# The second routing: one round per sequence of 1024 tokens, all engine programs written out, ranks' prefix on TensorE

**Trace summary.** How to read it: one execution, slowest core, us unless ns; L and a number is a source line. 1 busy time by engine, 2 the same in 40 slices (tenths; PEclk the granted TensorE clock), 3 DMA queues, 4 the chain that set the end, 5 groups by cost and what they waited for, 6 DMA issues and landing times. The chain is left out here.

```text
span 2145.9 us, 59131 instructions
## 1 busy us (share of the span) xinstructions
PE 1684.0 (78%) x18513; PEld 1200.2 (56%) x18513; DVE 1458.5 (68%) x3940; ACT 1200.3 (56%) x2321; POOL 1444.5 (67%) x1151
## 2 busy tenths in 40 slices
PE   7978999999999999986762998477777775101997
PEld 3424777767677777745652887244444443000997
DVE  5757888888888888846874443388888786710553
ACT  4636888888888888875650554134444444021443
POOL 0005999999999999993775333788888874065565
PEclk9978999999999999996555999699999897555999
DMA  4753222222222222212332333300000000132332
GB/s 153 249 191 113 63 69 67 72 63 68 69 64 71 66 67 72 64 60 89 107 110 87 127 123 123 108 20 20 20 20 20 18 14 4 41 125 91 92 103 61
DMA packets 158120, 169.68 MB, mean 79 GB/s; under 512 B 39521, under 2 KB 124392, under 8 KB 157960
## 3 DMA queue, kind: packets, MB, share of 16 engines
q1 hardware_dynamic: 143128, 137.02, 20.7%
q0 software_dynamic: 13824, 29.43, 4.3%
q10 hardware_dynamic: 1008, 0.92, 0.1%
HBM read 93.57 MB, written 73.97 MB: 78 GB/s over the span
## 5 line engine op out<-in xcount | busy, mean ns | idle before, releaser
L776 DVE TENSOR_REDUCE halfmax<-p_m 128x1 f32<-128x512 f32 x1024 | 634.4, 677 | 124.8 <-PE p_m L644 124.3
L763 ACT ACTIVATE probs<-p_s,ESCALE 128x512 f32<-128x512 f32 x1024 | 635.1, 689 | 26.2 <-PE p_s L674 12.5
L674 PE MATMUL p_s<-qa,ka 98*32 98x512 f16 x4096 | 496.4, 383 | 10.6 <-DMA qa<-max_lo 7.9
L644 PE MATMUL p_m<-ka,qa 96*32 96x512 f16 x4096 | 483.0, 390 | 12.9 <-DMA vh<-v 12.1
L593 POOL TENSOR_TENSOR sum_p<-sum_p,probs 128x1024 f32<-128x1024 f32 x192 | 456.3, 2377 | 11.0
L681 PE MATMUL p_o<-probs,vh 128*32 128x256 f32 x4096 | 365.7, 380 | 0.3 <-ACT probs L763 0.3
L1659 PE MATMUL ln_p_cum<-ln_kv,c_tri 128*128 128x512 f32 (+1 forms) x384 | 168.0, 582 | 89.7 <-POOL ln_kv L1603 89.7
L644 PEld LDWEIGHTS p_m<-ka,qa 96*32 96x32 f16 x4096 | 160.3, 97 | 114.9 <-DVE halfmax L776 31.8
L1316 ACT ACTIVATE e_h<-e_p_h,e_w 128x256 f32<-128x256 f32 x316 | 126.1, 473 | 172.5 <-PE e_p_h L1295 172.3
L674 PEld LDWEIGHTS p_s<-qa,ka 98*32 98x32 f16 x4096 | 173.9, 96 | 81.0 <-ACT probs L763 12.9
L681 PEld LDWEIGHTS p_o<-probs,vh 128*32 128x32 f32 x4096 | 187.9, 111 | 43.8 <-ACT probs L763 1.0
(11 more groups left out here) (300 smaller groups left out, 2874.3 us busy)
## 6 DMA issues: line engine op xcount, KB each, us to landing
e_xb<-xs SPq DMA_DIRECT2D x40, 257.0 KB, 2.7
e_xb<-xs SPq DMA_DIRECT2D x78, 128.0 KB, 2.0
ys<-e_y SPq DMA_DIRECT2D x78, 128.0 KB, 1.9
v<-pj_v SPq DMA_DIRECT2D x8, 1024.0 KB, 5.0
qa<-q SPq DMA_DIRECT2D x64, 128.0 KB, 2.8
ka<-k SPq DMA_DIRECT2D x64, 128.0 KB, 2.7
vh<-v SPq DMA_DIRECT2D x64, 128.0 KB, 2.2
o<-ot SPq DMA_DIRECT2D x64, 128.0 KB
```

The source lines that it names most:

```text
L644: mm = nc.tensor.matmul(max_bank(s, n)[j * DH0:(j + 1) * DH0, :], qa[s][0:KA, (n // 2) * P + j * DH0:(n // 2) * P + (j + 1) * DH0], ka[s][ ...
L674: mm = nc.tensor.matmul(score_bank(s, k, h)[j * DH0:(j + 1) * DH0, :], ka[s][:, cols], qa[s][:, q], start=True, stop=True, tile_position=( ...
L763: nc.scalar.activation(probs[k][:, h * HALF:(h + 1) * HALF], score_bank(s, k, h)[:, :], ACT.Exp, scale=ESCALE[:, 0:1]).then_inc(probs_d, 1)
L776: nc.vector.reduce_max(halfmax[s % 2][:, n // 2, n % 2:n % 2 + 1], max_bank(s, n)[:, :], AX.X).then_inc(max_read, 1)
```

**Timings so far.**

- time, median of 3 runs: 2150.32 us (2149.63 to 2151.22)
- profiled execution: time, span of its trace: 2147.66 us, 2145.9 us
- busy share of the span: PE, DVE, ACT, POOL: 78%, 68%, 56%, 67%
- 1040 to 1060 us, within the routing: busy us of 20: PE, DVE, ACT, POOL: 15.73, 16.64, 12.59, 15.11
- the same stretch: granted clock of TensorE, DMA share: 0.59, 0.31

**Computes.**

```python
# 8 sequences of 1024 tokens, D = 128
x = x + attn0(layernorm(x))            # 8 heads of 32, softmax
h = layernorm(x)                       # the part below: the routing, 14 experts, top 2
probs = softmax(h @ gate_w.T)
top2_p, top2_i = top_k(probs, 2)
w = top2_p / maximum(top2_p.sum(-1, keepdims=True), 1e-10)
all_out = gelu(h @ w1 + b1) @ w2 + b2  # per expert; each token needs only its two
x = x + clip(h + w[0] * out[i0] + w[1] * out[i1], -100, 100)
x = x + linear_attn1(layernorm(x))     # 16 heads of 8, causal
x = x + ffn1(layernorm(x))             # top-1 of 8 experts, capacity 1280
```

**Change tried.**

`route2` now works in 8 rounds of 8 tiles (one sequence each), all of them written out instead of a loop. Within a round TensorE, ScalarE and VectorE take most steps for 8 tiles at once; attention, transposes and copies stay in halves of 4 tiles with two PSUM buffers each. ScalarE normalises straight into XN, from where the indirect DMAs read; the copies to XN and the four `xn` buffers go. The prefix over tiles moves from VectorE (`seen`) to TensorE: one matmul of the identity with `base`, one of the triangle with `both`, and one of all ones for each of the 8 tiles, all into one accumulation of up to 9 x 14 columns, the last 14 of which are the next `base`. The two best are taken from the unnormalised exponentials; all divisions are made once, in `gates`, ahead of the last round's slots. The slots stay in f32 until GpSimd copies a round's 16 columns to integers, and the tables no longer convert them back. Attention output is loaded into four buffers instead of two. The order of a round's steps on VectorE and TensorE is in the diff.

```diff
-        R = 4
-        xn = [sb(f"xn{s}", [P, G, D]) for s in range(R)]
-        slot = [sb(f"slot{s}", [P, G * 2], I32) for s in range(R)]
...
+        ST = KT
+        oT = oT + [sb(f"oT{i}", [P, 2, GT]) for i in range(2, 4)]
+        slot = [sb(f"slot{i}", [P, ST * 2], I32) for i in range(2)]
...
+            for n in range(2, GROUPS):
+                b, i = n // 2, n % 2
+                if n >= 4:
+                    apart(sp, y_d, n - 3, passed)
                 for cc in range(2):
-                    b = g[0] * (R // 2) + g[1] // 2
-                    sp.dma_start(oT[i][:, cc, :], o0[bass.ds(b * H0 + cc * 4, 4), :, i * GT:(i + 1) * GT]
-                                 .rearrange("h d t -> (h d) t")).then_inc(oT_in[i], 16)
-
-            groups(sp, lambda g: load(g) if exists(g) and not (isinstance(number(g), int) and number(g) < 2) else None)
-            sp.wait_ge(zeros_d, 3)
+                    sp.dma_start(oT[n % 4][:, cc, :], o0[b * H0 + cc * 4:b * H0 + cc * 4 + 4, :, i * GT:(i + 1) * GT]
+                                 .rearrange("h d t -> (h d) t")).then_inc(oT_in[n % 4], 16)
+            sp.wait_ge(zeros_d, 1)
...
+            def ranks(b):
+                pe.wait_ge(hot_d, b + 1)
+                pe.wait_ge(set_d, 2)
+                from_first(pe, pos_read, b)
+                from_first(pe, base_d, b)
+                nc.tensor.matmul(pos_ps, c["ident"][:, :], base[:, :].unsqueeze(1).broadcast_to([P, ST + 1, E0]),
+                                 start=True, stop=False, skip_group_check=True)
+                nc.tensor.matmul(pos_ps[:, 0:ST, :], c["stri"][:, :], both[:, :, :], start=False, stop=False, skip_group_check=True)
+                for t in range(ST):
+                    mm = nc.tensor.matmul(pos_ps[:, t + 1:ST + 1, :], c["ones"][:, :], both[:, t:t + 1, :].broadcast_to([P, ST - t, E0]),
+                                          start=False, stop=(t == ST - 1), skip_group_check=True)
+                mm.then_inc(pos_d, 1)
+
+            for b in range(2):
+                for i in range(2):
+                    attention(b, i)
+            for b in range(B):
+                for i in range(2):
+                    turn(b, i)
+                for i in range(2):
+                    logits(b, i)
+                if b + 2 < B:
+                    attention(b + 2, 0)
+                ranks(b)
+                if b + 2 < B:
+                    attention(b + 2, 1)
...
+            def copy_turned(b, i):
+                act.wait_ge(pxT_d, 2 * b + i + 1)
+                from_first(act, gate_d, 2 * b + i - 1)
+                nc.scalar.copy(xT[i][:, :], p_xT[i][:, :]).then_inc(xT_d, 1)
+
+            def exponentials(b):
+                act.wait_ge(shift_d, b + 1)
+                nc.scalar.activation(prob[:, :, :], prob[:, :, :], ACT.Exp).then_inc(exp_d, 1)
+
+            def keep_bests(b):
+                act.wait_ge(choice, 2 * b + 2)
+                nc.scalar.copy(GATE[:, b * ST * 2:(b + 1) * ST * 2].rearrange("p (t k) -> p t k", k=2), best[:, :, 0:2]).then_inc(gates_d, 1)
+
+            roots(0)
+            for i in range(2):
+                normalise(0, i)
+            for b in range(B):
+                for i in range(2):
+                    copy_turned(b, i)
+                exponentials(b)
+                if b + 1 < B:
+                    roots(b + 1)
+                    for i in range(2):
+                        normalise(b + 1, i)
+                keep_bests(b)
...
+            def best_two(b):
+                dve.wait_ge(exp_d, b + 1)
+                from_first(dve, gates_d, b)
+                for t in range(ST):
                     last = nc.vector.max(best[:, t, :], prob[:, t, :])
...
+                last.then_inc(best_d, 1)
+
+            def mark_experts(b):
+                dve.wait_ge(best_d, 2 * b + 1)
+                for k in range(2):
+                    last = nc.vector.scalar_tensor_tensor(out=hot[:, k, :, :], in0=at[:, :, k].unsqueeze(2).broadcast_to([P, ST, E0]), scalar=1.0,
+                                                          in1=c["iota"][:, 0:E0].unsqueeze(1).broadcast_to([P, ST, E0]),
+                                                          op0=ALU.mult, op1=ALU.is_equal)
+                last.then_inc(best_d, 1)
+                dve.wait_ge(best_d, 2 * b + 2)
+                from_first(dve, pos_d, b)
+                nc.vector.tensor_tensor(both[:, :, :], hot[:, 0, :, :], hot[:, 1, :, :], ALU.add).then_inc(hot_d, 1)
+
+            def find_slots(b):
+                dve.wait_ge(pos_d, b + 1)
+                nc.vector.tensor_tensor(placed[:, :, :, :], hot[:, :, :, :],
+                                        pos_ps[:, 0:ST, :].unsqueeze(1).broadcast_to([P, 2, ST, E0]), ALU.mult).then_inc(pos_read, 1)
+                nc.vector.tensor_copy(base[:, :], pos_ps[:, ST, :]).then_inc(base_d, 1)
+                dve.wait_ge(pos_read, b + 1)
+                nc.vector.tensor_reduce(tabs["slotf"][:, b * ST * 2:(b + 1) * ST * 2].rearrange("p (t k) -> p k t", k=2), placed[:, :, :, :],
+                                        AX.X, ALU.add).then_inc(places, 1)
+
...
+            def gates():
+                pairs = GATE[:, :].rearrange("p (t k) -> p t k", k=2)
+                dve.wait_ge(gates_d, B)
+                dve.wait_ge(choice, 2 * B)
+                nc.vector.reciprocal(totals[:, :], totals[:, :]).then_inc(gates_d, 1)
+                dve.wait_ge(gates_d, B + 1)
+                nc.vector.tensor_tensor(pairs, pairs, totals[:, :].unsqueeze(2).broadcast_to([P, TILES, 2]), ALU.mult).then_inc(gates_d, 1)
+                dve.wait_ge(gates_d, B + 2)
+                nc.vector.tensor_tensor(sums[:, :], pairs[:, :, 0], pairs[:, :, 1], ALU.add).then_inc(gates_d, 1)
+                dve.wait_ge(gates_d, B + 3)
...
+            for i in range(2):
+                add_attention(0, i)
+            scales(0)
+            for i in range(2):
+                add_attention(1, i)
+            for b in range(B):
+                shift_logits(b)
+                best_two(b)
+                if b + 1 < B:
+                    scales(b + 1)
+                find_experts(b)
+                mark_experts(b)
+                if b + 2 < B:
+                    add_attention(b + 2, 0)
+                if b == B - 1:
+                    gates()
+                find_slots(b)
+                if b + 2 < B:
+                    add_attention(b + 2, 1)
+            dve.wait_ge(set_d, 2)
+            dve.wait_ge(base_d, B)
+            nc.vector.tensor_tensor(now[:, :], base[:, :], start[:, :], ALU.subtract).then_inc(tabs_d, 1)
...
-            def scatter(g):
-                s = g[1]
-                apart(pool, slot_d, number(g) + 1, passed)
-                for t in range(G):
-                    for k in range(2):
-                        pool.indirect_dma_start(xs[:, :], bass.IndirectOffsetOnAxis(ap=slot[s][:, t * 2 + k:t * 2 + k + 1], axis=0),
-                                                xn[s][:, t, :], None).then_inc(rows_out[s], 16)
-
-            def iteration(g):
-                if exists(after(g, -2)):
-                    scatter(after(g, -2))
-                q, s = after(g, -3)
-                if exists((q, s)):
-                    apart(pool, rows_out[s], (q + 1) * G * 2 * 16, sent)
-
-            pool.sem_inc(sent, SENT0)
-            groups(pool, iteration)
-            pool.wait_ge(rows_out[R - 1], GROUPS // R * G * 2 * 16)
+            for b in range(B):
+                pool.wait_ge(places, b + 1)
+                if b >= 2:
+                    pool.wait_ge(rows_out[b % 2], b // 2 * ST * 2 * 16)
+                nc.gpsimd.tensor_copy(slot[b % 2][:, :], tabs["slotf"][:, b * ST * 2:(b + 1) * ST * 2]).then_inc(slot_d, 1)
+                apart(pool, slot_d, b + 1, passed)
+                for i in range(2):
+                    for t in range(G):
+                        for k in range(2):
+                            n = (i * G + t) * 2 + k
+                            pool.indirect_dma_start(xs[:, :], bass.IndirectOffsetOnAxis(ap=slot[b % 2][:, n:n + 1], axis=0),
+                                                    group_of(XN, 2 * b + i)[:, t, :], None).then_inc(rows_out[b % 2], 16)
+            for i in range(2):
+                pool.wait_ge(rows_out[i], B // 2 * ST * 2 * 16)
```

More of the change, by code:

```diff
@@ L892, in find_rows @@
     step(3, nc.vector.tensor_tensor(jump[:, :], upto[:, 1:experts], upto[:, 0:experts - 1], ALU.subtract))
-    step(4, nc.vector.tensor_copy(slotf[:, :], SLOT))
-    step(5, nc.vector.tensor_tensor(over[:, :, :], slotf[:, :].unsqueeze(2).broadcast_to(shape),
+    step(4, nc.vector.tensor_tensor(over[:, :, :], slotf[:, :].unsqueeze(2).broadcast_to(shape),
                                     region[:, 1:experts].unsqueeze(1).broadcast_to(shape), ALU.is_ge))
[L896 to L899, removed]
+    step(5, nc.vector.tensor_tensor(over[:, :, :], over[:, :, :], jump[:, :].unsqueeze(1).broadcast_to(shape), ALU.mult))
```

(165 more changed lines are left out.)

68 lines of the change are left out of this document (11 added, 57 removed).

**Predicted.** GpSimd's 128 serial indirect DMAs (161 us) were taken to pace the routing. First DMA 12 to 13 us later, plus 4 us for copies and waits, less about 3 us of small waits: 13 us slower, 2164 us, range 2156 to 2176.

**Outcome.** New time over old: 1.0036, so close to no change.

The change takes 2158.16 us (median of 17 runs) against 2150.60 us before (17 runs): ratio 1.0036, 95% interval 1.0028 to 1.0044, that is 7.7 us more by the ratio, 6.0 to 9.5. The prediction said slower, 2164 us, 2156 to 2176: the time lies inside that range, near its lower end. The profiled execution took 2159.15 us, its span is 2157.4 us; the one before it is 11.5 us shorter, and part of that difference is not the routing's, as the rows show.

The account below looks back on a forecast made before the run.

Parts of the forecast that it names:

- the conversion: GpSimd, each round: a copy and a wait added, some 0.5 us each, 4 us in all.
- The pace: Routing: GpSimd's 128 indirect DMAs, 1.26 us each, 161 us, set the pace; work taken from VectorE and ScalarE almost worthless.
- the fill: Routing's start: eight tiles instead of four must be through before the first DMA, 12 to 13 us later.
- small waits for slots that would vanish: GpSimd in the routing: loses about 3 us of small waits it had before, set against the added time.
- a second round's attention ahead of the first transposes: Before the first DMA: one more attention product on TensorE and the wait for its load, 3 us later.
- a second group's maxima: Before the first DMA: a second group's maxima and indices add 1.5 us.
- statistics, normalising and logits of a second group: Before the first DMA: a second group's logits add 1.7 us, its statistics, sum and normalising 3 us.
- the ranks' 20 instructions: Before the first DMA: ranks of 20 matmul instructions instead of 4, 0.22 us each, add 3.5 us.
- The second danger: Each round: chain of 20.5 us against GpSimd's 20.2 + 0.5; GpSimd may starve by a microsecond a round.
- The strongest way to the other side: Issue between DMAs: straight programs, static addresses cut 0.3 to 0.15 us, 19 us go, 2144 us; faster by over 0.2%: 0.06.

**Why the prediction was right, and where its sum was off.**

The prediction had the direction and the mechanism: a serial row of DMAs on GpSimd that ends later when it starts later. It said 13 us slower, measured were 7.7. Its errors went both ways: far too much for the later start, too little for the conversion, and one term was missing.

- **The pace.** The prediction said that GpSimd's 128 indirect DMAs, 1.26 us each, pace the routing, and that work taken from VectorE and ScalarE in the steady part is worth nothing. Right: GpSimd is as busy after (125.8 us of DMAs) as before (125.7), VectorE lost 52 us of busy time, and the kernel is 7.7 us slower, not faster. With 25 us of additions put on VectorE the changed kernel stayed at the same time (ratio to the kernel before 1.0038 against 1.0036), while the old one rose by 22.8 us with 27 us.
- **The main cause.** The change made the kernel slower (ratio 1.0036, 7.7 us) because the first DMA waits until eight tiles have been through, and because GpSimd converts each round's slots itself. With the conversion back on VectorE and rounds of four tiles instead of eight, everything else of the change kept, the kernel took 2149.68 us, ratio 0.9997 (0.9987 to 1.0007): all of the loss is gone. The larger part is the fill, the time from the stage's start to the first DMA: going from eight to four tiles, with the conversion already on VectorE, gave 6 us. That a late first DMA goes through to the end was shown on the old kernel: with the first DMA held back by 13.8 us and nothing else changed, the last DMA came 11.8 us later and the time rose by 10.1 us.
- **The conversion.** I had 4 us for it (8 times 0.5), less 3 us of small waits for slots that would vanish. Alone in the old kernel, 16 conversions on GpSimd lengthened the stretch from the first DMA to the last by 12.2 us and the kernel by 10.3 us. In the changed kernel the seven that lie in that stretch, at 0.73 us, make 5 us; it grew by 3.1 us, since the old kernel's waits for slots went: four waits behind the first, 3.5 us together, of which 1.2 us (four times 0.30) would have been issue anyway, so 2.3 us; the held-back old kernel gained 2.0 us there. So my 4 less 3 was 1 us, measured were 3.1. Undoing the conversion in the changed kernel took 4.0 us off the stretch, but only 2.4 us, within the scatter of the runs, off the time.
- **The fill, the step that failed in size.** I put it at 12 to 13 us; the two profiles show 4.6 us (6 us on average over more profiles, as the last section shows). Two terms were wrong. First, 3 us for a second round's attention ahead of the first transposes. The products do stand first in TensorE's order, but they end at 984.45 us, and the transposes' input comes only 1.17 us later, from ScalarE. The first transposes start 10.3 us after the stage's start against 9.5 in the old kernel (timeline of the changed kernel):

```profile
975.31 9.14 PE L1002 MATMUL r_p_y<-r_wo,r_oT 128*128 128x128 f32 x64 [6.21 <-PEq L418]
...
983.92 3.19 ACT L1057 ACTIVATE XN<-X,r_shift,r_rstd 128x128 f32<-128x128 f32 x8 [0.47 <-DVE r_shift L1114]
...
985.62 0.66 PE L1010 MATMUL r_p_xT<-c_ident,XN 128*128 128x128 f32 x4 [1.17 <-ACT XN L1057]
...
989.82 0.28 DVE L1119 TENSOR_REDUCE r_top<-r_p_g 128x8 f32<-128x112 f32 x1 [1.92 <-PE r_p_g L1018]
...
994.70 0.49 PE L1026 MATMUL r_p_pos<-r_base,c_ident 128*128 128x126 f32 x2 [1.60 <-DVE r_both L1147]
...
997.96 0.39 DVE L1151 TENSOR_TENSOR r_placed<-r_hot,r_p_pos 128x224 f32<-128x224 f32 x1 [1.40 <-PE r_p_pos L1030]
```

  Second, I called the work taken from VectorE worthless everywhere and charged 1.5 us for a second group's maxima. In the fill GpSimd doesn't hide it yet. From the logits to the ranks' first matmul the old kernel took 5.5 us for four tiles, with the divisions, the conversion of indices and the running sum in it; the new one takes 4.9 us (989.82 to 994.70) for eight. Of the old 5.5 us the last 0.7 were TensorE's: VectorE had the ranks' input ready at 989.44, but the second group's logits stood ahead of the ranks. VectorE's part is thus 4.7 us before and 4.8 after, for twice the tiles. The old kernel's rows, from its own timeline:

```profile
982.26 0.66 PE L1039 MATMUL r_p_xT<-c_ident,r_xn 128*128 128x128 f32 x4 [2.27 <-ACT r_xn L1081]
...
984.71 0.22 DVE L1146 TENSOR_REDUCE r_top<-r_p_g 128x4 f32<-128x56 f32 x1 [2.10 <-PE r_p_g L1047]
...
988.85 0.59 DVE L1175 TENSOR_TENSOR r_seen<-r_seen,r_both 128x14 f32<-128x14 f32 x3
...
989.27 1.06 PE L1047 MATMUL r_p_g<-r_wg,r_xT 128*128 128x14 f32 x8 [0.67 <-ACT r_xT L1091]
...
990.18 0.41 PE L1055 MATMUL r_p_pos<-r_both,c_stri 128*128 128x56 f32 x2
...
990.85 0.22 DVE L1188 TENSOR_TENSOR r_place<-r_p_pos,r_start 128x56 f32<-128x56 f32 x1 [0.52 <-PE r_p_pos L1056]
```

  Reckoned from each stage's start, the logits are there 2.5 us later (989.82 - 975.31 = 14.5 against 12.0), the ranks begin 1.9 us later (19.4 against 17.5), and are read 4.5 us later (22.65 against 18.1). So everything up to the logits, a second round's attention included, cost 2.5 us, where I had 7.7 (3 for the attention, 4.7 for statistics, normalising and logits of a second group); the choice cost 0.6 less than before, where I had 1.5 more; the ranks' 20 instructions cost 3.3 us against 0.7, 2.6 more, where I had 3.5.
- **A term I didn't have.** The next stage's first load comes 4.8 us behind the last DMA instead of 6.2. All four profiles of the written-out programs show 4.8 to 4.9, the four of the loop 6.1 to 6.2. It gives back 1.3 us; its cause wasn't tried. The sum of the measured terms is 4.6 + 3.1 - 1.3 = 6.4 us in the two profiles (7.8 with the average fill), against 7.7 us by the ratio.
- **The second danger** was that a round's own chain of steps, put at 20.5 us, would outlast GpSimd's 20.7 us, and that GpSimd would starve. The chain takes 16.5 us (the last step to the slots starts at 998.38, then at 1014.91), and GpSimd waited for slots only before the first DMA. In the second round what is left of the attention behind 998.38 took 3.1 us (3.5 foreseen), transposes and logits 3.5 (6), the choice 5.0 (6.5), the ranks 4.5 (4.5):

```profile
1001.32 1.81 PE L1010 MATMUL r_p_xT<-c_ident,XN 128*128 128x128 f32 x8
...
1005.05 0.27 DVE L1119 TENSOR_REDUCE r_top<-r_p_g 128x8 f32<-128x112 f32 x1 [1.27 <-PE r_p_g L1018]
...
1010.00 0.79 PE L1026 MATMUL r_p_pos<-r_base,c_ident 128*128 128x126 f32 x2 [3.10 <-DVE r_both L1147]
...
1014.48 0.39 DVE L1151 TENSOR_TENSOR r_placed<-r_hot,r_p_pos 128x224 f32<-128x224 f32 x1 [2.62 <-PE r_p_pos L1030]
```

  Part of the saving at transposes and logits is a higher granted clock (0.76 from 1001 to 1005 us, against the 0.50 to 0.59 of the rows that my times came from). The clock is not all of it: the choice is VectorE's and ScalarE's work, and the ranks ran at a granted clock of 0.50 and took what I had foreseen.
- **The strongest way to the other side** was that written-out programs with static addresses would halve the 0.3 us of issue between DMAs and gain 19 us. It didn't happen: 0.31 us per DMA before and after.

**What to carry to other kernels.**

Where one engine issues a serial row of transfers without gaps, the stage lasts as long as its start delay plus the row; larger rounds that make all other engines cheaper then only move the start back. Keep the first round small, and put no conversion on the issuing engine: its result is waited for there, at four times its own duration. Work of an engine in the shadow is worth nothing in the steady part but counts in the fill as far as it is on the path to the first transfer, so cost the two separately.

**What the runs showed of the hardware.**

The end of the last round in the changed kernel, GpSimd and VectorE on one timeline:

```profile
1145.49 0.95 POOL L1217 DMA_INDIRECT xs<-XN,r_slot  x1 [0.30 <-issue]
1146.44 0.21 POOL L1211 CAST r_slot<-t_slotf 128x16 int32<-128x16 f32 x1
...
1147.41 1.89 DVE L893 TENSOR_TENSOR t_over<-t_slotf,t_region 128x1664 f32<-128x1664 f32 x1
1147.47 2.69 POOL L1217 DMA_INDIRECT xs<-XN,r_slot  x1 [0.81 <-POOL r_slot L1211]
1149.34 1.89 DVE L895 TENSOR_TENSOR t_over<-t_over,t_jump 128x1664 f32<-128x1664 f32 x1
1150.66 1.41 POOL L1217 DMA_INDIRECT xs<-XN,r_slot  x1 [0.51 <-issue]
1151.26 1.89 DVE L896 TENSOR_REDUCE t_moved<-t_over 128x128 f32<-128x1664 f32 x1
1152.38 0.96 POOL L1217 DMA_INDIRECT xs<-XN,r_slot  x1 [0.30 <-issue]
```

- GpSimd starts its conversion right behind a DMA (1145.49 + 0.95 = 1146.44) without the 0.30 us of issue, but the DMA that reads the result starts 0.81 us after the conversion's end.
- An indirect DMA's 0.96 us on GpSimd became 2.69 us while VectorE ran two wide operations (a comparison and a product) with two inputs each in SBUF, and stayed 0.96 beside a reduction just as long with one input. The page "SBUF — State Buffer" of the Trainium skill, section "Who interferes with whom", says that a DVE instruction with two SBUF inputs contends with a GpSimd instruction that reads SBUF, and that a reduction doesn't; the trace agrees. The same section infers that such an operation doesn't stall descriptor generation; for these indirect DMAs, whose busy time on GpSimd is the making of descriptors, the 2.69 us say otherwise. Four DMAs beside the wide operations of the tables were longer than usual in each kernel, by 2.9 us together before and 2.8 after, so it doesn't enter the difference.
- The fill depends on TensorE's clock once more of it is TensorE's. Three profiles in which the same chain leads to the first round's slots had fills of 24.7, 26.5 and 28.7 us (the changed kernel, it with the conversion on VectorE, it with the added load, whose first additions run beside the ranks: VectorE had ended them and waited 0.83 us for TensorE). Their 16 instructions of the logits took 2.1, 1.9 and 3.4 us, at a granted clock of 0.87, 1.00 and 0.50 in just these stretches; their 20 rank instructions took 3.2, 4.5 and 4.5 us at 0.71, 0.50 and 0.50. The clock alternates between its levels of 2.4 and 1.2 GHz within the stage, at other places in each execution. The old kernel's order gave 20.1, 20.8 and 21.1 us in three profiles (itself, with the added load, with the conversion on GpSimd). This spread is why one profile's fill, 4.6 us more, isn't yet the term's size; the mean difference over these profiles is 6 us.
